# Hadamard over units taken on the activations, and phi and the linear difference added by TensorE in float32

### Which function is being tuned?

```python
def _rk4_step(q, p, drive, coupling, bias):          # 256 steps in sequence, 512 oscillators
    dq1, dp1 = _derivative(q, p, drive, coupling, bias)
    dq2, dp2 = _derivative(q + 0.5*DT*dq1, p + 0.5*DT*dp1, drive, coupling, bias)
    dq3, dp3 = _derivative(q + 0.5*DT*dq2, p + 0.5*DT*dp2, drive, coupling, bias)
    dq4, dp4 = _derivative(q + DT*dq3, p + DT*dp3, drive, coupling, bias)
    ...
def _derivative(q, p, drive, coupling, bias):
    i_couple = jnp.tanh(q) @ coupling.T
    dq = q - q**3/3.0 - p + drive + i_couple + bias
    dp = EPSILON*(q + ALPHA - BETA*p)
    return (dq, dp)

hidden = jax.nn.silu(x @ W1.T) * (x @ W3.T)          # x: the trace of q, 256 x 512; hidden: 256 x 2048
hidden = fwht(hidden)                                # Walsh-Hadamard transform over the 2048 units
out = hidden @ W2.T
# x = x + out; then attention over the channels and a mixture of experts, not touched by the change
```

### What was edited?

`ID`, `phi` and `diff` become float32 in the addition (`ID32`). The products of zeros between stages go. The main tiles stream 48 columns in place of 64, and their chunks are 4, 14, 14 in place of 6, 14, 12. The butterflies on `w_down` go; the transform over units is done on the hidden activations instead, in four levels, for 128 tokens from step 134 on, for 64 from step 213 on, and for 64 in `ffn`. VectorE's spare slot of stage 0 goes. `w_down` is split in steps 4 to 67, and the preparation for attention moves from GpSimd in `ffn` to ScalarE and VectorE in steps 80 to 104.

```diff
-WARM = 48
-MAIN = (0, 6, 20, 32)
+TILE = 48
+MAIN = (0, 4, 18, 32)
-        phi, diff = sb("phi", [P, DC], F16), sb("diff", [P, DC], F16)
+        phi, diff = sb("phi", [P, DC]), sb("diff", [P, DC])
+        ID, ID32 = sb("ID", [P, P], F16), sb("ID32", [P, P])
...
                 def add(changes, h):
-                    return pe.matmul(bank_half(par, h), ID[:], changes[:, half[h]], start=False, stop=False,
+                    return pe.matmul(bank_half(par, h), ID32[:], changes[:, half[h]], start=False, stop=False,
                                      skip_group_check=True)
...
-                    ins = pe.matmul(main_ps[:, m * LANE:m * LANE + 64], CW[:, wp, k, m * P:(m + 1) * P],
-                                    Th[:, t % 2, k:k + 1].to_broadcast([P, 64]), start=(n == 0),
+                    ins = pe.matmul(main_ps[:, m * LANE:m * LANE + TILE], CW[:, wp, k, m * P:(m + 1) * P],
+                                    Th[:, t % 2, k:k + 1].to_broadcast([P, TILE]), start=(n == 0),
...
             def fill_first(t):
-                    warm_up(256, t)
+                n, at = gate_job(t)
+                if n is not None:
+                    project(n, 8 * at, 8 * at + 4)
+                j, first, last = down_at(t, 0)
+                if j is not None:
+                    down_early(j, first, last)
...
             def fill_last(t):
-                    warm_up(384, t)
-                    warm_up(256, t)
...
-                    elif s < 3:
-                        warm_up(384, t)
-                    elif t < LAST:
+                    elif s == 3 and t < LAST:
                         fill_last(t)
...
-            def butterfly():
...
+            def level_early(lev, a, minus):
+                if lev == 0:
+                    dve.wait_ge(hf_ready, a + 2)
+                else:
+                    dve.wait_ge(level_own, own.level)
+                src, dst, far = HF[lev % 2], HF[1 - lev % 2], 1 << lev
+                dve.tensor_tensor(dst[:, a + far * minus], src[:, a], src[:, a + far],
                                   ALU.subtract if minus else ALU.add).then_inc(level_own, 1)
...
                 seed(0, cubic[:], part[:])
-                spare(t, 0)
...
-        @block.gpsimd
-        def _(pool):
-            prepare(pool)
```

More of the change, by code:

```diff
@@ new lines, with gate_job, late_job @@
+JOBS = HC + HC // 2
+LATE_FIRST = (194, 200, 207)
+LATE_DENSE = 214
+MIX_EARLY, MIX_LATE = 186, 234
+HAD_SCALE = 4 * H ** -0.5
+def gate_job(t):
+    n, at = divmod(t - GATE_FIRST, GATE_EVERY)
+    return (n, at) if 0 <= n < HC else (None, None)
+def late_job(t, stage):
+    if stage == 0:
+        for m, first in enumerate(LATE_FIRST):
+            if 0 <= t - first < 6:
+                return HC + m, t - first
+        m, at = divmod(t - LATE_DENSE - 1, 3)
+        at = 2 * at + 1
+    else:
+        m, at = divmod(t - LATE_DENSE, 3)
+        at = 2 * at
+    return (HC + 3 + m, at) if 0 <= m < 5 else (None, None)
@@ new lines, in gated_job, with mix_place, mix_at @@
+def gated_job(t):
+    n, at = divmod(t - GATE_FIRST, GATE_EVERY)
+    if at == 0 and 1 <= n <= HC:
+        return n - 1
+    n, at = late_job(t, 0)
+    return n if at == 5 else None
+def mix_place(t):
+    if t < MIX_EARLY or gated_job(t) is not None:
+        return -1
+    return t - MIX_EARLY - sum(t > first + 5 for first in LATE_FIRST)
+def mix_at(t):
+    if t >= MIX_LATE:
+        j, at = divmod(t - MIX_LATE, 3)
+        return (HC // 2 + j, at) if j < HC // 4 else (None, None)
+    j, at = divmod(mix_place(t), 3)
+    return (j, at) if 0 <= j < HC // 2 else (None, None)
@@ new lines, in down_at, with early_levels @@
+def down_at(t, stage):
+    j, at = divmod(mix_place(t), 3)
+    if stage == 0:
+        j, first, last = j - 1, (3, 8, 11)[at], (4, 9, 12)[at]
+    else:
+        j, first, last = (j - 1, j - 1, j)[at], (4, 9, 0)[at], (8, 11, 3)[at]
+    return (j, first, last) if 0 <= j < HC // 2 and t < MIX_LATE else (None, 0, 0)
+def early_levels():
+    at, free = {}, 0
+    for i in range(HC // 2):
+        free = max(free, 8 * i + 4)
+        ops = [(0, 2 * i, minus) for minus in range(2)]
+        if i % 2:
+            ops += [(1, 2 * i - 2 + a, minus) for a in range(2) for minus in range(2)]
+        if i % 4 == 3:
+            ops += [(2, 2 * i - 6 + a, minus) for a in range(4) for minus in range(2)]
+        for n, op in enumerate(ops):
+            at[free + n] = op
+        free += len(ops)
+    return at
@@ L150, in bank_half, with piece, columns, job_bank @@
             return state[:, 2 * par + h, :].rearrange("p (m n) -> p m n", n=LANE)[:, 0:2, 0]
[L152 to L179, removed]
+        def piece(t, first, pieces):
+            n = t - first
+            return divmod(n, PARTS) if 0 <= n < pieces else (None, None)
+        def columns(quarter):
+            return slice(quarter * P, quarter * P + P)
+        def job_bank(n):
+            return had_ps if n < HC and n % 2 else gu_ps
+        def top(j, side):
+            return HF[0][:, j + side * HC // 2] if j < HC // 2 else HL[0][:, j - HC // 2 + side * HC // 4]
+        def mixed_pair(j, part):
+            if j < HC // 2:
+                return mix0[:, j:HC:HC // 2, part]
+            j -= HC // 2
+            return mixL[:].rearrange("p (x u c) h n -> p x u c h n", x=2, c=2)[:, :, j, :, part, 0:LATER - EARLY]
+        def mixed_unit(j, side, part):
+            if j < HC // 2:
+                return mix0[:, j + side * HC // 2, part]
+            u = 2 * (j - HC // 2) + side * HC // 2
+            return mixL[:, u:u + 2, part, 0:LATER - EARLY]
+        def in_halves(j, x):
+            return x if j < HC // 2 else x.rearrange("p (c n) -> p c n", c=2)
         half = [slice(0, 2), slice(2, 4)]
@@ L246, in couple_main, with kick, project @@
                     ins.then_inc(main_ready, 1)
[L248 to L255, removed]
+            def kick():
+                pe.matmul(acc0[:, :], zero[:, 0:P], zero[:, :], start=True, stop=True)
+            def project(n, first, last):
+                late = n >= HC
+                chunks = (2 * (n - HC), 2 * (n - HC) + 1) if late else (n,)
+                w = P // len(chunks)
+                if first == 0:
+                    if n > 1:
+                        pe.wait_ge(hf_ready, n if late else n - 1)
+                    pe.wait_ge(x_ready, LATER if late else EARLY)
+                    pe.wait_ge(wu_lo, 8 * HC)
+                products = [(c, which, wp, xp, k) for c in range(len(chunks)) for which in range(2)
+                            for wp, xp in ((0, 0), (1, 0), (0, 1)) for k in range(DC)]
                 for i in range(first, last):
-                    which, wp, xp, k = products[i]
-                    ins = pe.matmul(gu_ps[:, which * w:(which + 1) * w], WU[:, n % HC, which, wp, k * P:(k + 1) * P],
-                                    X[:, xp, k, 0:EARLY] if n < HC else X[:, xp, k, EARLY:LATER],
+                    c, which, wp, xp, k = products[i]
+                    o = which * P + c * w
+                    ins = pe.matmul(job_bank(n)[:, o:o + w], WU[:, chunks[c], which, wp, k * P:(k + 1) * P],
+                                    X[:, xp, k, EARLY:LATER] if late else X[:, xp, k, 0:EARLY],
                                     start=(i % (3 * DC) == 0), stop=(i % (3 * DC) == 3 * DC - 1), skip_group_check=True)
@@ L262, in project_early, with transform @@
                     ins.then_inc(gu_done, 1)
[L264 to L272, removed]
+            def transform(j):
+                pe.wait_ge(hid_ready, 2 * j + 2)
+                if j == 0:
+                    pe.wait_ge(hf_ready, HC)
+                else:
+                    pe.wait_ge(mix_ok, 2 * j)
+                for side in range(2):
+                    o = slice(side * P, side * P + P)
+                    pe.matmul(had_ps[:, o], HAD[:], hid[:, side, 0], start=True, stop=False, skip_group_check=True)
+                    ins = pe.matmul(had_ps[:, o], HAD[:], hid[:, side, 1], start=False, stop=True, skip_group_check=True)
+                ins.then_inc(had_done, 1)
@@ L273, in down_early @@
+            def down_early(j, first, last):
                 if first == 0:
-                    pe.wait_ge(wd_lo, 4 * (c + 1))
-                    pe.wait_ge(mix_ok, c + 1)
+                    pe.wait_ge(mix_ok, 2 * j + 2)
+                    pe.wait_ge(wd_lo, PARTS * HC)
                 for i in range(first, last):
-                    cols, hp, wp = products[i]
+                    side, (cols, (hp, wp)) = i // 6, [(cols, parts) for cols in range(2) for parts in ((0, 0), (0, 1), (1, 0))][i % 6]
+                    c = j + side * HC // 2
@@ new lines, in fill_first @@
+                if n is not None:
[3 more added lines that the diff above has]
+                    down_early(j, first, last)
+                n, at = late_job(t, 0)
+                if n is not None:
+                    project(n, 8 * at, 8 * at + 8)
+            def fill_last(t):
```

(234 more changed lines are left out.)

334 lines of the change are left out of this document (115 added, 219 removed).

### What did one profiled run look like?

The page is one execution under the profiler, slowest core; times in us unless marked ns, Lnnn a source line. Parts: engine busy times, 40 slices in busy tenths (PEclk is TensorE's granted clock), DMA queues, the critical chain, the costliest instruction groups (busy, mean ns, idle before and its releaser), DMA issues. The chain is left out here.

```text
span 1286.2 us, 83068 instructions; the slowest of 8 cores (1258.7 to 1286.2 us)
## 1 busy us (share of the span) xinstructions
PE 1220.1 (95%) x30947; PEld 1052.8 (82%) x30947; DVE 1195.7 (93%) x12548; ACT 584.8 (45%) x4663; POOL 500.0 (39%) x2362
## 2 busy tenths in 40 slices
PE   8989999999999998999999999999999997799898
PEld 5878888888888887899999999899999974466675
DVE  6989999999999999999999999999999985677797
ACT  4434444444444443444444444444444433576563
POOL 2434444444444444444444444444444451011100
PEclk9999999999999999999999999999999999555599
DMA  4120000000000002000000000000000001950000
GB/s 121 51 85 18 18 18 19 20 19 21 21 21 21 21 21 72 5 5 5 5 5 5 5 5 5 5 5 5 6 5 5 5 6 45 290 191 2 2 1 17
DMA packets 14951, 38.64 MB, mean 30 GB/s; under 512 B 3664, under 2 KB 10576, under 8 KB 13776
## 3 DMA queue, kind: packets, MB, share of 16 engines
q1 hardware_dynamic: 14544, 33.32, 8.6%
HBM read 30.70 MB, written 2.62 MB: 26 GB/s over the span
## 5 line engine op out<-in xcount | busy, mean ns | idle before, releaser
L203 PE MATMUL osc_state<-osc_Tl,osc_CW 128*128 128x48 f16 x16384 | 615.7, 184 | 30.1 <-issue 5.8
L203 PEld LDWEIGHTS osc_state<-osc_Tl,osc_CW 128*128 128x128 f16 x16384 | 505.8, 96 | 119.9 <-DVE osc_Tl L554 100.6
L364 ACT ACTIVATE osc_T<-osc_state 128x2 f32<-128x2 f32 x2046 | 328.9, 172 | 581.8 <-PE osc_state L208 581.8
L236 PE MATMUL osc_main<-osc_Th,osc_CW 128*128 128x64 f16 x8192 | 377.4, 193 | 3.8 <-DVE osc_CW L441 3.8
L208 PE MATMUL osc_state<-osc_phi,osc_ID 128*128 128x2 f16 x2048 | 330.8, 171 | 3.2 <-DVE osc_phi L563 1.7
L367 ACT ACTIVATE osc_square<-osc_state 128x2 f32<-128x2 f32 x2046 | 323.7, 167 | 0.0
L554 DVE TENSOR_TENSOR osc_Tl<-osc_T,osc_Th 128x2 f16<-128x2 f32 x2048 | 316.4, 159 | 7.6 <-ACT osc_T L364 7.2
L236 PEld LDWEIGHTS osc_main<-osc_Th,osc_CW 128*128 128x128 f16 x8192 | 312.3, 97 | 4.9 <-DVE osc_CW L441 4.3
L559 DVE SCALAR_TENSOR_TENSOR osc_cube<-osc_square,osc_state 128x2 f32<-128x2 f32 x1536 | 224.4, 148 | 0.0
L208 PEld LDWEIGHTS osc_state<-osc_phi,osc_ID 128*128 128x128 f16 x2048 | 196.2, 96 | 7.5 <-DVE osc_phi L563 3.2
L567 DVE SCALAR_TENSOR_TENSOR osc_R<-osc_state,osc_R 128x4 f32<-128x4 f32 x1536 | 186.0, 152 | 0.0
(11 more groups left out here) (181 smaller groups left out, 2097.7 us busy)
## 6 DMA issues: line engine op xcount, KB each, us to landing
stage<-w_up SPq DMA_DIRECT2D x16, 512.0 KB, 3.9
RU<-moe_up SPq DMA_DIRECT2D x4, 2048.0 KB, 23.2
RD<-moe_down SPq DMA_DIRECT2D x1, 4096.0 KB, 41.9
RD<-w_down SPq DMA_DIRECT2D x1, 3072.0 KB, 16.4
qk<-qkv_qkp SPq DMA_DIRECT2D x16, 128.0 KB, 2.4
RD<-coup SPq DMA_DIRECT2D x1, 1024.0 KB, 7.0
RD<-w_down SPq DMA_DIRECT2D x1, 1024.0 KB, 11.2
wst<-w_qkv SPq DMA_DIRECT2D x1, 768.0 KB, 8.5
```

Of the source, the lines that this page charges most:

```text
L203: return pe.matmul(state[:, 2 * par + m // 2, o:o + WARM], CW[:, 0, k, m * P:(m + 1) * P], Tl[:, par, k:k + 1].to_broadcast([P, WARM]), st ...
L236: ins = pe.matmul(main_ps[:, m * LANE:m * LANE + 64], CW[:, wp, k, m * P:(m + 1) * P], Th[:, t % 2, k:k + 1].to_broadcast([P, 64]), start= ...
L364: act.activation(T[:, 1 + t % 2 if s == 0 else 0, half[h]], source(h), ACT.Tanh, scale=unit).then_inc(tanh_ready, 1)
```

### What were the times without the change?

| what | value |
|---|---|
| time, median of 3 runs | 1288.44 us (1288.11 to 1289.21) |
| profiled execution: its own time, its span | 1287.98 us, 1286.2 us |
| spans of the 8 cores | 1258.7 to 1286.2 us |
| busy: PE, DVE, ACT, POOL | 95%, 93%, 45%, 39% |
| granted TensorE clock, 60 to 1070 us | 0.99 to 1.00 |
| L208, the identity products (phi and diff) | 2560, 171 ns mean |
| L203, the coupling tiles | 16384, 184 ns mean |
| L249, the products of zeros | 521, 126.6 us busy |
| L484, the butterflies on VectorE | 256 of 128x128, 280 ns mean |
| L845, VectorE's subtraction in `ffn` | 16 of 128x64, 492 ns mean |

### Faster or slower?

Run time went up by 93.8%.

The kernel became almost twice as slow: 2497.53 us (2489.26 to 2498.84, 4 runs) against 1288.28 us, a ratio of 1.9375 with a 95% interval of 1.9323 to 1.9428. The profiled execution took 2489.26 us, its slowest core 2487.5 us; the eight cores lie between 2464.8 and 2487.5 us, with a mean granted clock of 0.527 to 0.542.

What follows compares the result with a forecast made beforehand. The prediction took the recurrence to bound the kernel, as a ring of addition, tanh, Tl and coupling tiles with no engine fully loaded. It summed 1288 + 84 + 9 - 16 - 5 = 1360 us, 8 times in 10 between 1264 and 1390 us.

Steps and rivals of the forecast that it cites:

- The direction: The whole kernel: slower at 0.69, within 0.2% at 0.04, faster at 0.27.
- the part of the change that costs: TensorE's phi additions, now in float32: their price was taken as the main term, 84 us.
- the price of an addition: TensorE in the recurrence: a float32 addition costs about 0.08 us more, from transposes at an estimated 0.11 us.
- its count: Recurrence: four first-half additions a step over 255 steps count, 84 us.
- the ring: Recurrence, first half: addition on TensorE, tanh, Tl, eleven tiles, next addition; bounds the kernel, closing after about 0.92 us.
- the second halves: Second-half additions on TensorE: 9 us for two stages with full gaps, 48 columns giving part back.
- the sum: All terms for the whole kernel: 1288 + 84 + 9 - 16 - 5 = 1360 us.
- the clock: TensorE without products of zeros idles longer and its clock could fall, costing far more; no size given.
- VectorE's butterfly in stage 0: Between tanh and tiles: it delays the ring by 0.13 us in some 128 steps, giving back 16 us.
- GpSimd's preparation for attention: Feed-forward tail: it leaves, where VectorE's subtractions stretched, a gain of 5 us.

### Why was the prediction wrong?

The forecast was 1360 us, from 1264 to 1390; the kernel took 2497.53 us. The direction and the part of the change that costs were right, the size was not, by two steps.

**The main cause.** The float32 additions cost 1227 us: with phi, diff and their identity back in float16 and nothing else undone the kernel took 1270.05 us, and with only these three made float32 the kernel before took 2504.53 us. They cost in two ways: a price at the full clock, some 400 to 460 us, and TensorE's clock, which stays at half through the recurrence and takes the rest, some 770 to 830 us. What it is in these additions that keeps the clock down, their weight loads, their second record or their few columns, no run separates.

**The step that failed first: the price of an addition.** The prediction put it at 0.08 us more than a float16 one, by halving the spacing of the float32 transposes in attention, 0.22 us, to 0.11 us for the full clock. Measured at the full clock it is 0.20 us more: 0.22 us from one addition to the next in float32, 0.027 us in float16 (with 96 columns a tile in both). The halving was sound, though the mean clock of 0.69 that the prediction gave for it doesn't yield it: those eight transposes ran at 0.50, and on core 3 of the kernel before eight took 1.09 us at a clock of 1.00, about 0.12 us apart.

```profile
1110.41 1.09 PE L1041 MATMUL att_Tps<-idS,att_Pr 128*128 128x128 f32 x8 [0.28 <-ACT att_Pr L1073]
```

What failed was the choice of the measure: a transpose of attention is one record in the trace, a float32 addition is two, each with a weight load. The weight loads show it too, here first the kernel with 96 columns and float32 additions, then the one with 48 columns and float16 additions, both at the full clock:

```profile
L293 PEld LDWEIGHTS osc_state<-osc_phi,osc_ID 128*128 128x128 f32 x4096 | 618.6, 191 | 0.0
```

```profile
L293 PEld LDWEIGHTS osc_state<-osc_phi,osc_ID 128*128 128x128 f16 x2048 | 196.2, 96 | 4.6 <-DVE osc_phi L693 1.5
```

One load in float32 takes 191 ns against 96, and there are two to an addition. The Trainium skill, "TensorE: Matmul & The Clock Gate", section "Weight-path perf modes — Fast Weight Load (FWL) and DoubleRow", says that the fast weight load is not used for float32; the longer load agrees, 191 against 96 ns. "FP8 and Floating Point Precision" of the Trainium skill, section "TensorE Precision Notes", counts four passes through the array for true float32; the trace shows two records to an addition, and what goes on within one no run here shows.

**The same step, its count.** The prediction let four additions a step count, those of the first half, because the ring from sums to tanh to tiles was the limit, and gave the second halves 9 us in all. A step has ten, five of them in the first half, as stage 0 adds `diff` there too. With additions of 0.22 us TensorE itself is the limit: in the short stretch where the changed kernel's clock was full (1897 to 1911 us on its slowest core) a step took 5.72 us against 3.93 us with float16 additions, 1.79 us for ten additions. Over 255 steps that is 456 us, where the sum had 84 and 9 us. With 96 columns a tile, where the slowest core's clock was 0.95 to 1.00 with either type, the same difference was 398 us (2024.11 against 1625.69 us), and 421 us on the cores whose clock stayed full.

**The step that failed second: the clock.** The prediction saw that the clock could fall, but for the wrong reason, the missing products of zeros, and gave it neither a price nor a place in the range. Without the products of zeros and with float16 additions the clock stayed at 0.99 to 1.00 from 60 us on. With float32 additions between tiles of 48 columns all eight cores were at 0.50 by 26 us, within some 10 us of the recurrence's start, and stayed there but for stretches of at most 21 us; with the products of zeros and 64 columns kept, the slowest core fell at about 82 us. A step of the changed kernel takes 8.92 us at the half clock against 5.72 us for a step of the same kind at the full one. The 1227 us less the price at the full clock, 398 to 456 us, leave some 770 to 830 us for the clock. The proof that it is the clock: with 96 columns in the tiles in place of 48, and all the float32, the clock stayed at 1.00 and the kernel took 2024.11 us, 473 us less, though each step streamed more.

**What was right.** The prediction took VectorE's butterfly in stage 0 for a delay of the ring, worth 16 us. With float16 additions and the rest of the change, tanh and tiles behind stage 0 lie 0.42 us apart (402.62 to 403.04 us), where with the butterfly it was 0.55 us (403.82 to 404.37 us in the kernel before). A step at 400 us takes 3.92 us where it took 4.04 us: 0.12 us in some 128 steps, about 15 us. The recurrence ended 24 us earlier in that run (1027.3 against 1051.3 us), and began 0.8 us earlier; of the other 8 us or so some 5 lie in the first 16 steps (3.97 us each against 4.37 us), and I have not traced them to one cause.

**A small term with the wrong sign.** That GpSimd's preparation for attention leaves the feed-forward tail was to give 5 us. With float16 additions the tail, from the last column of the oscillator's trace to the last residual, takes 36.0 us (1027.3 to 1063.3 us) where it took 27.3 us (1051.3 to 1078.6 us). Windows of that run, with the granted clock third from the end:

```profile
1027.00:1036.00 9.00, 7.68 (x167) 7.54 (x164) 4.78 (x23) 1.36 (x7) 0.00 (x0) 0.62 0.01 3
1036.00:1046.00 10.00, 7.15 (x227) 6.71 (x223) 7.66 (x40) 2.25 (x10) 0.00 (x0) 1.00 0.02 4
1046.00:1064.00 18.00, 14.32 (x56) 5.83 (x56) 6.49 (x21) 3.09 (x8) 0.00 (x0) 0.81 0.00 1
```

GpSimd is gone from the tail, but TensorE's clock is 0.62 and 0.81 in two of the stretches, where it was 1.00 before, and the last products now wait for all levels of the transform, while before each unit was projected, transformed and multiplied in turn. Which of the two costs more was not run apart.

### What carries over to other kernels?

A small float32 product is not a float16 one with some columns more: price it from a float32 product in a trace, not from a transpose, and count its records. Ten of them a step, two columns each, made a step of 3.93 us 1.79 us longer at the full clock. And look at the granted clock first when a time nearly doubles, not at the busy shares: here a few tiny products kept the clock at half for all the others. Two runs that stream more columns, useless ones, with the product in either type, tell the clock from the price of the product. If the precision is wanted, the clock has to be looked after with it, or the sum be tried on another engine, which no run here did.

### What did the runs show that was not expected?

More work made the kernel faster: 96 columns in place of 48 in all 96 coupling and main tiles of a step took it from 2497.53 to 2024.11 us. Nothing in the prediction pointed to it; only the trace of the changed kernel did. TensorE and its weight loads were about as busy in both, 97% and 93% against 98% and 92%, so that only the granted clock, 0.50 against 1.00 in the recurrence, shows the difference.

On the slowest core of the changed kernel the clock came back for about 14 us (1897 to 1911 us) and was lost again, on three other cores for stretches of up to 21 us, on the other four not at all in the recurrence. So one trace held the same additions at both levels, 0.42 and 0.22 us apart.

The products of zeros, 126.6 us of TensorE's busy time before, were not needed for the clock as long as the additions were in float16: from 60 us on it stayed at 0.99 to 1.00 without them.
